# Lookup kernel of a recommendation tower: another order of TensorE's work, of pair reads and of table halves

**Profile.** One profiled execution on the slowest core, in us unless ns is written; L12 is line 12 of the kernel. 1 busy time (PEld: TensorE's weight loads), 2 busy tenths in 40 slices (PEclk: granted clock), 3 DMA queues, 4 the chain that ended last, 5 costly groups with the idle time before them and its releaser, 6 DMA issues.

```text
span 428.1 us, 9812 instructions
## 1 busy us (share of the span) xinstructions
PE 346.2 (81%) x4060; PEld 322.0 (75%) x4060; DVE 218.0 (51%) x446; ACT 160.5 (37%) x282; POOL 277.2 (65%) x284
## 2 busy tenths in 40 slices
PE   0557898759998899949997499966999699949637
PEld 0557897749997889849996499856899599949535
DVE  2567988552575447742575417744177525730210
ACT  2544155312454234412453035421245224532512
POOL 6777777777777777777777756777277775730000
PEclk9999899888999899978999599996999789988969
DMA  6995572573235824563346523465133741240030
GB/s 177 261 227 148 111 214 82 141 158 80 70 107 107 151 57 88 128 138 75 76 109 104 129 63 57 110 136 105 33 89 105 136 101 43 86 102 0 10 62 0
DMA packets 52867, 44.66 MB, mean 104 GB/s; under 512 B 33420, under 2 KB 44948, under 8 KB 52824
## 3 DMA queue, kind: packets, MB, share of 16 engines
q1 hardware_dynamic: 35880, 24.98, 27.8%
q0 software_dynamic: 8832, 18.11, 15.6%
q10 hardware_dynamic: 8112, 0.96, 1.5%
HBM read 38.04 MB, written 5.98 MB: 103 GB/s over the span
## 4 chain that ended last, share of the span: by engine, by line
PE 66%; DMA 12%; POOL 6%; DVE 5%; ACT 4%; issue 4%; ACTq 3%; SPq 0%; DVEq 0%
PE ps_hot L497 28%; PE ps_gram L517 11%; PE ps_mlp L542 11%; DMA pairs<-gram_scratch 8%; PE ps_mlp L548 7%; PE ps_turn L483 6%; POOL rows L460 6%; ACTq L332 3%; DMA rows<-in_tbl,idx 3%; PE ps_mlp L552 2%; ACT x_hi L571 2%; ACT x L571 2%; DVE x_lo L732 2%; DVE onehot L705 2%; DVE tab_lo L691 1%
## 5 line engine op out<-in xcount | busy, mean ns | idle before, releaser
L460 POOL DMA_INDIRECT rows<-in_tbl,idx x276 | 276.3, 1001 | 100.9 <-issue 80.5
L497 PE MATMUL ps_hot<-onehot,tab_hi 125*128 125x256 f32 x588 | 170.1, 319 | 37.5 <-DVE onehot L705 37.4
L705 DVE TENSOR_SCALAR onehot<-ids_b,row_no 125x512 fp32r<-125x512 int32 (+1 forms) x326 | 144.3, 477 | 95.4 <-PE ps_hot L497 93.5
L497 PE MATMUL ps_hot<-onehot,tab_lo 125*128 125x256 f32 x588 | 158.3, 299 | 0.0
L497 PEld LDWEIGHTS ps_hot<-onehot,tab_hi 125*128 125x128 f32 x588 | 121.6, 207 | 43.2 <-DVE onehot L705 38.9
L497 PEld LDWEIGHTS ps_hot<-onehot,tab_lo 125*128 125x128 f32 x588 | 122.3, 208 | 0.2
L517 PE MATMUL ps_gram<-x 128*54 128x54 f32 x2048 | 59.5, 215 | 7.4 <-ACT x L571 3.1
L483 PE MATMUL ps_turn<-ident,rows 128*128 128x128 f32 x292 | 47.2, 280 | 21.8 <-DMA rows<-in_tbl,idx 21.0
L517 PEld LDWEIGHTS ps_gram<-x 128*54 128x54 f32 x2048 | 55.3, 131 | 12.2 <-issue 3.8
L343 DVE COPY cells<-ps_gram 54x432 f32<-54x432 f32 x64 | 39.1, 611 | 48.4 <-PE ps_gram L517 43.6
L571 ACT ACTIVATE x<-ps_turn 128x512 f32<-128x512 f32 (+1 forms) x68 | 45.1, 666 | 39.2 <-PE ps_turn L483 39.0
(11 more groups left out here) (40 smaller groups left out, 128.1 us busy)
## 6 DMA issues: line engine op xcount, KB each, us to landing
ids_b<-in_ids_t SPq DMA_DIRECT2D x31, 256.0 KB, 6.2
gram_scratch<-cells SPq DMA_DIRECT2D x64, 91.1 KB
rows<-in_tbl,idx POOLq DMA_INDIRECT x276, 7.0
pairs<-gram_scratch SPq DMA_DIRECT2D x72, 26.0 KB
x<-in_tbl SPq DMA_DIRECT2D x3, 448.0 KB
ids_b<-in_ids_t SPq DMA_DIRECT2D x8, 128.0 KB, 4.0
rows<-in_r_dense_output SPq DMA_DIRECT2D x16, 64.0 KB
w<-in_tbl SPq DMA_DIRECT2D x2, 448.0 KB
```

The lines of the kernel that those rows point to most:

```text
L460: pool.indirect_dma_start(rows[:, t % 2, row_slot[f], :], None, tables[f - 1], bass.IndirectOffsetOnAxis(ap=idx[:, t, f - 1:f], axis=0)).t ...
L497: last = nc.tensor.matmul(ps_hot[unit % 2][:, j, :], tab[0:VP, s, :], onehot[0:VP, n % OH_BUFS, j, :], start=(s == 0 and part == 0 and j = ...
L705: nc.vector.tensor_scalar(onehot[0:VP, n % OH_BUFS, 0:many, :], ids_b[0:VP, unit % IDS_BUFS, 0:many, :], row_no[UNIT_STEPS[u]][0:VP, s:s + ...
```

**Timings so far.**

| what | value |
|---|---|
| time, median of 3 runs | 430.2 us (423.87 to 436.17) |
| time of the profiled execution | 429.96 us |
| its span | 428.1 us |
| TensorE matmul busy | 346.2 us (81%) |
| VectorE busy | 218.0 us (51%) |
| ScalarE busy | 160.5 us (37%) |
| GpSimd busy | 277.2 us (65%) |
| mean granted TensorE clock | 0.928 |

**Computes.**

```python
combined = jnp.concatenate([dense_output[:, None, :], embeddings], axis=1)   # (2048, 27, 128)
interactions = jnp.einsum('bfd,bgd->bfg', combined, combined)
iu, ju = jnp.triu_indices(F, k=1)
z = jnp.concatenate([dense_output, interactions[:, iu, ju]], axis=1)
...
h = jnp.concatenate([z, r_dense_output], axis=1)
h = jnp.maximum(h @ W_top1 + b_top1, 0.0)    # 607 -> 512
h = jnp.maximum(h @ W_top2 + b_top2, 0.0)    # 512 -> 256
y = h @ W_top3                               # 256 -> 1
```

**Change tried.** In the plan, the turns of a chunk's second tile stand ahead of the MLP of the chunk before, not behind it, and 22 items of the next chunk's lookups (hot steps, and the takings of finished lookups) stand between the first tile's grams and that MLP: 10, then 4 among the turns, then 8 behind the split. The grams of the second tile stay behind the MLP. In the first chunk, six steps stand ahead of the first turns. SyncE reads all 15 lines of pairs of a chunk, where it read 9 and ScalarE 6; in the last chunk ScalarE still reads its 6. At the start, ids and the dense tile are loaded earlier, tables 7 and 6 change places, and VectorE makes the low table halves of the next unit in step 4 of a unit, not in step 0 of their own.

```diff
-    EARLY, MORE = UNIT_STEPS[0], 12
-
-    def fetches(c):
-        return [("fetch", c, k) for k in range(KP)]
+    EARLY = UNIT_STEPS[0]
+    BEHIND, WITH_TURNS, AHEAD_OF_MLP, IN_MLP = 10, 4, 8, 4
 
     plan = []
-    for c in range(CHUNKS):
-        last = c == CHUNKS - 1
-
-        early = [] if last else hot_items(c + 1, 0, EARLY)
-        more = [] if last else hot_items(c + 1, EARLY, EARLY + MORE)
+    for c in range(CHUNKS - 1):
+        late, ahead = hot_items(c, -LATE_STEPS) if c else [], hot_items(c + 1, 0, -LATE_STEPS)
+
+        early, ahead = ahead[:EARLY + 1], ahead[EARLY + 1:]
         if c == 0:
-            plan += spread(turns(0), hot_items(0))
-            plan += grams(0) + [("low", 7)] + early + [("low", 8)] + more
+            first = hot_items(0)
+            plan += first[:6] + spread(turns(0), first[6:])
+            plan += grams(0) + [("low", 7)] + early + [("low", 8)]
         else:
-            plan += spread(turns(2 * c)[:-1], hot_items(c, -LATE_STEPS)) + turns(2 * c)[-1:]
-            plan += early[:4] + spread(grams(2 * c), fetches(c - 1)) + early[4:]
-            plan += [("split", c - 1)] + more[:9]
-            plan += mlp(c - 1, 1) + more[9:11] + mlp(c - 1, 2) + more[11:] + mlp(c - 1, 3)
-
-        fill = [] if last else hot_items(c + 1, EARLY + MORE, -LATE_STEPS)
-        plan += spread(turns(2 * c + 1), fill[:-4]) + fill[-4:]
-        plan += spread(grams(2 * c + 1), [] if c else [("w1", k) for k in slices])
-        plan += [] if last else [("dense_split", c)]
-    plan += fetches(CHUNKS - 1) + [("last_split", k) for k in slices]
+            plan += spread(turns(2 * c)[:-1], late) + turns(2 * c)[-1:] + early[:4] + grams(2 * c) + early[4:]
+        behind, ahead = ahead[:BEHIND], ahead[BEHIND:]
+        with_turns, ahead = ahead[:WITH_TURNS], ahead[WITH_TURNS:]
+        before_mlp, ahead = ahead[:AHEAD_OF_MLP], ahead[AHEAD_OF_MLP:]
+        in_mlp, ahead = ahead[:IN_MLP], ahead[IN_MLP:]
+        plan += behind + spread(turns(2 * c + 1), with_turns)
+        if c:
+            plan += [("split", c - 1)] + before_mlp
+            plan += mlp(c - 1, 1) + in_mlp[:2] + mlp(c - 1, 2) + in_mlp[2:] + mlp(c - 1, 3)
+        else:
+            plan += [("w1", k) for k in slices] + before_mlp + in_mlp
+        plan += ahead + grams(2 * c + 1) + [("dense_split", c)]
+
+    c = CHUNKS - 1
+    plan += spread(turns(2 * c)[:-1], hot_items(c, -LATE_STEPS)) + turns(2 * c)[-1:] + grams(2 * c)
+    plan += [("split", c - 1)] + mlp(c - 1, 1) + mlp(c - 1, 2) + mlp(c - 1, 3)
+    plan += turns(2 * c + 1) + grams(2 * c + 1)
+    plan += [("fetch", c, k) for k in range(KP)] + [("last_split", k) for k in slices]
...
             sp.dma_start(idx[:, 0:1, :], of_tile[:, 0:1, :]).then_inc(idx_in[0], 16)
+            load_ids(0)
             load_table(0)
-            load_ids(0)
+            load_dense(0)
...
-            load_dense(0)
...
-            for n in range(5, len(hot)):
+            for n in (5, 7, 6, 8):
...
-                        read_pairs(nc.sync, what[0] // TILES, sp_lines)
+                        read_pairs(nc.sync, what[0] // TILES, sp_lines if what[0] == NT - 1 else lines)
...
+                if c == 0 and (n == 0 or s == 4 and u + 1 < len(units_of(0))):
+                    for t in UNITS[u + 1 if n else 0]:
+                        low_part(hot.index(t))
                 if s == 0:
-                    if c == 0:
-                        for t in UNITS[u]:
-                            low_part(hot.index(t))
```

More of the change, by code:

```diff
@@ L173, in build @@
-        plan += spread(turns(2 * c + 1), fill[:-4]) + fill[-4:]
-        plan += spread(grams(2 * c + 1), [] if c else [("w1", k) for k in slices])
-        plan += [] if last else [("dense_split", c)]
-    plan += fetches(CHUNKS - 1) + [("last_split", k) for k in slices]
-    plan += [("mlp", CHUNKS - 1, 1, m, k) for k in slices for m in range(M1)]
-    plan += mlp(CHUNKS - 1, 2) + mlp(CHUNKS - 1, 3)
+            first = hot_items(0)
+            plan += first[:6] + spread(turns(0), first[6:])
@@ L180, in slice_rows @@
+    plan += turns(2 * c + 1) + grams(2 * c + 1)
+    plan += [("fetch", c, k) for k in range(KP)] + [("last_split", k) for k in slices]
+    plan += [("mlp", c, 1, m, k) for k in slices for m in range(M1)] + mlp(c, 2) + mlp(c, 3)
     def slice_rows(k):
```

**Predicted.** GpSimd was taken as the remaining bound: 44.0 us of gathers in a 49.2 us chunk, at most 5.2 us to gain. About 4 us a chunk, 20 us in all, almost nothing at start and end, gave 410 us (400 to 424).

**Outcome.** The edit cost 3.5% of the run time.

The changed kernel took 441.69 us (median; 439.58 to 444.95) against 428.42 us for the kernel before, which ran beside it: a ratio of 1.0353, with a 95% interval of 1.0224 to 1.0482. It is slower, by 13 us at the medians.

The account below looks back on a forecast made before the run.

Parts of the forecast that it names:

- The step that failed: Between first tile's grams and the split: 13 moved lookup steps cover about 6 us, turns two more, about the longest stop.
- The other side: SyncE's 15 reads bring id lists and dense rows late, TensorE waits as before: 432 us; within 2% 0.17, slower 0.06.
- The size of the gain: In each chunk about 4 us gained, 20 us in all, of at most 5.2 us a chunk.
- The limit from GpSimd: A chunk's 34 gathers at 1.29 us each need 44.0 us of its 49.2 us, so at most 5.2 us gained.
- Almost nothing for the start: At the kernel's start and end the order is nearly the same, so almost no gain was counted there.

**Why the prediction was wrong.**

The forecast was 410 us (400 to 424), faster; the kernel took 441.69 us and is 3.5% slower.

**Main cause.** In the new order TensorE stops in each chunk for one-hot matrices that wait for a list of ids, and SyncE issues that list behind 15 reads of pairs. VectorE waited 30.2 us for such lists. With SyncE's order alone changed, so that the list goes out ahead of the reads, the wait was 1.9 us and the kernel took 416.07 us; with a fourth buffer for lists, which asks for them earlier and leaves the reads where they are, no such wait was left and it took 416.26 us. Two different ways to make the list early took away the same 25 us, each measured in another set than the 441.69 us.

**The step that failed** was "the steps alone cover about 6 us and the turns, by my estimate, two more: about the longest stop". It asked only whether the moved work is long enough to fill the wait for the pairs, not whether the moved work's own inputs are there. The 13 lookup steps need the lists of the next units (a unit is the one or two tables that one list serves). In the kernel before, one such list, that of a chunk's third unit, went out at 231.12 us, behind 9 reads, and VectorE first read it at 243.75, behind the split of 240.15: 12.6 us for a load that took 6.0 to 6.6 us in the chain of the changed kernel. SyncE's and VectorE's rows in the kernel before:

```profile
225.57 5.08 SPq L332 DMA_DIRECT2D pairs<-gram_scratch  x9
...
231.12 0.45 SPq L362 DMA_DIRECT2D ids_b<-in_ids_t  x1
```

```profile
243.75 0.52 DVE L705 TENSOR_SCALAR onehot<-ids_b,row_no 125x512 fp32r<-125x512 int32 x1 [0.44 <-PE ps_hot L497]
```

In the changed kernel the same list of another chunk went out at 192.13 us, and VectorE was ready for it at 192.68. The change moved the need forward, past the split, and the issue back, behind six more reads (8.54 us of issue, where the nine took 5.08).

**The other side was named, and not weighed.** The prediction gave "SyncE, which now issues 15 reads in a row, brings id lists and dense rows late" as the strongest way to the other side, with 432 us; no change had a chance of 0.17 and slower 0.06. The mechanism was the right one for the lists. The profile before could have given it more weight: SyncE's issues show when a list goes out, and this with the time that the list takes to land stands against when the moved steps want it.

**The interaction.** Each part alone gains against the 431.28 us of the kernel before beside them. With all reads on SyncE and the old order the kernel took 412.93 us; with the new order and the reads on both engines it took 421.10 us; both together took 441.69 us. The prediction counted on both at once, since the one would bring the pairs earlier and the other would cover their way. But the reads help where the split is the stop, and the new order takes the split out of the chain; what is left of the reads there, as we read it, is their cost, the issue time ahead of the list.

**The size of the gain** that was forecast, about 4 us a chunk, came out once the list was early. With the list ahead of the reads the MLPs came at 110.33 to 335.61 us, 45.06 us a period, 4.1 us under the 49.2 of before. The limit from GpSimd, 44.0 us for 34 gathers, held too: in that kernel a gather took (279.1 + 82.7) / 276 = 1.31 us, 44.6 us for 34, and GpSimd waited for TensorE for 1.2 us in all. But this does not bear out the forecast's way to it: the reads alone, in the old order, gave 412.93 us, no less of a gain than the new order with the list early. What the new order adds to the reads is not shown; with either, little is left above GpSimd's pace: GpSimd waited for TensorE for 4.6 us with the reads alone, and for 19.3 us in the kernel before. In the kernel with four buffers for lists the gathers and their issue fill 280.8 + 83.6 = 364.4 us of a span of 415.9 us.

**The start.** "Almost nothing for the start" was wrong in the trace, where the first MLP came 12.2 us later, but this did not set the time while the lists were late: with the fourth tile's turns put back behind the first MLP, that MLP came 8.2 us earlier and the kernel still took 440.58 us. What the late start costs when the lists are early was not measured.

**Why slower, and not just the same.** The stops for lists, 4.5 to 6.1 us a chunk on VectorE, are of the size of the stops that they replaced (up to 7.4 us on TensorE), and a period grew from 49.2 to 50.2 us. That late lists took the gain is shown by the experiments. How the 10.5 us between the two spans divide is read from the two traces only: some 5 us over the five periods, and the rest at the start and the end together. In the five periods TensorE's waits for one-hot matrices did not grow: 25.6 us, and 28.2 us in the kernel before. What grew is its busy time, by 2.3 us, and its waits for ScalarE, by 3.7 us.

The Trainium skill (DMA: Bandwidth & Descriptors, section "Issuing engines are not separate DMA queues") says that issuing from several engines at once saves only the time that the sequencer takes to initiate a DMA, "which is usually small relative to the DMA itself". A single read fits that roughly: 8.54 / 15 = 0.57 us of issue in the changed kernel, and 1.9 us for the last one to land in the kernel with only the reads moved. For a row of short transfers "small" does not hold in this trace: the 15 reads held SyncE for 8.54 us, longer than the 6.64 us which the list behind them took to land.

**What to carry to other kernels.**

Before you move work forward to fill a wait, list what the moved work itself needs, and look up when the engine that loads it can issue it: the wait you remove may have been hiding a load. An engine that only issues DMAs can be the late one, as SyncE was here when it walked its list of work in order; put the load that is wanted next ahead of a row of reads that is wanted later, or give it one buffer more. Two parts of a change that gain alone can cost together, so take them apart before you judge either.

**What the runs showed of the hardware.**

The stop costs more than its own length. TensorE's busy time and granted clock in four stretches of the changed kernel, before a stop, in it, and behind it (stretch, us, busy us, granted clock, share of the DMA engines, GB/s):

```profile
189.70:193.50 3.80, 3.72 (x31) 1.00 0.45 97
193.90:199.40 5.50, 0.00 (x0) 0.91 1.01 148
199.45:205.30 5.85, 5.85 (x27) 0.50 0.87 130
205.40:211.00 5.60, 4.66 (x39) 1.00 0.41 103
```

TensorE was idle for 5.50 us, and in the 5.85 us behind it the granted clock was 0.50, the lower of its two levels (1.2 GHz), though it was busy throughout; then it was 1.00 again (2.4 GHz). The chain shows the price: four matmuls took 0.85 us at 202.33, 0.21 us each, and sixteen took 1.93 us at 206.28, 0.12 us each. By an estimate from these two, 5.85 x 0.09 / 0.21 = 2.5 us are lost on top of the stop. The stop of the kernel before had the same tail, 0.51 in the 4.64 us behind it:

```profile
241.56:246.20 4.64, 4.64 (x22) 0.51 0.21 58
```

So the tail is no difference between the two, but it makes each stop that goes worth more than its length.
